# A depthwise convolution in split half-floats: input scaled by 2^-8, rounding left to the conversions, loops written out

## The chip, the cores and the metric

The kernel runs on one core of one Trainium2 chip. Five engines work side by side, each through its own list of instructions: TensorE (PE; its weight loads are shown apart as PEld), VectorE (DVE), ScalarE (ACT), GpSimd (POOL, unused here but for four constants) and SyncE (SP), which here only issues DMA transfers. They wait for one another on semaphores. The metric is the device time of one execution in microseconds (us), lower is better; the number that counts is the median of several runs.

## What is computed

The reference is a depthwise 3 x 3 convolution: 384 channels, 32 images of 56 x 56, every channel with its own nine weights, zero padding of one. The input is rounded down to a grid of 2^-16 and clipped; each weight is replaced by its sign times a power of two.

```python
def round_to_fixed(x):                       # FRAC_BITS = INT_BITS = 16
    delta = jnp.float32(2.0 ** (-FRAC_BITS))
    bound = jnp.float32(2.0 ** (INT_BITS - 1))
    q = jnp.clip(jnp.floor(x / delta) * delta, -bound, bound - 1)
    return x + jax.lax.stop_gradient(q - x)
...
xq = round_to_fixed(x)                       # x: (32, 384, 56, 56) float32
wq = round_power_of_2(weight)                # weight: (384, 1, 3, 3)
out = jax.lax.conv_general_dilated(xq, wq, window_strides=(1, 1), padding=((1, 1), (1, 1)),
                                   feature_group_count=C, dimension_numbers=('NCHW', 'OIHW', 'NCHW'))
```

## The kernel before

One channel's 32 images, padded, are laid out as one long line and cut into columns of 128 values. A tap of the convolution is then a shift along that line, and the nine taps of a channel are a banded matrix of 128 x 256, which PE multiplies with the columns: one half for a column, one for its neighbour. Three channels (`CH`) make a tile, `xb[:, i, :]`, 128 partitions x 2444 float32; there are 128 tiles, in 16 bodies of 8 (`STEP`).

Half-floats have too few bits for the input, so each tile is split into `hi` and `lo`, both float16, and PE multiplies both with the same bands and adds up: per channel 2 sides x 2 parts x 2 halves of 407 columns, so 24 matmuls a tile (line 349). The bands of the next body are built on PE as well (`build_bands`, line 330, four small matmuls a tile) and copied by ScalarE (line 201).

The steps of one tile, in order:

- SP loads it into one of 8 buffers `xb` (lines 144 and 156), as soon as the `lo` of the tile eight earlier is there.
- VectorE, `clip` (line 270): clamp to the range, in place.
- VectorE, `high_part` (line 279): add and subtract a large constant, so that `hi` is the input rounded coarsely.
- VectorE, `rest` (line 286): input minus a quarter step minus `hi`, in place. It reads two tensors.
- `floor` (line 294 on VectorE): add two constants, so that the float32 addition itself rounds to the grid. For tiles 2 and 6 of a body (`ON_ACT`) ScalarE does it instead, in two passes, lines 169 and 174; in the last body VectorE does all eight.
- ScalarE, `low_part` (line 186): subtract the constant again and write `lo`.
- PE, `convolve` (line 349), into three PSUM tensors `sums`, one for a channel.
- ScalarE, `evict` (line 194), three times, into one of 4 buffers `ob`.
- SP stores it (line 149).

The order is written by hand. VectorE works one tile ahead: `clip` of t + 1, `rest` of t, `high_part` of t + 1, `floor` of t. ScalarE takes `low_part` of t, then the three evictions of t - 1, then one copy of bands; where it floors, these five passes lie between its evictions. SP alternates: load of t + 8 once `lo` of t is there, store of t once its three evictions are there. The weights are quantised on VectorE in two pieces, the second behind tile 7 (`quantise_weights`, lines 247 to 264). The first body and the last are written out, the 14 between run in a hardware loop of two bodies a turn.

Of the kernel before, what the change touches and what calls it, by code (L numbers as in the profile page):

```python
# [7 lines left out]
ROW = W + 1  # L27
P = 128
# [5 lines left out]
assert IMAGE >= (H + 1) * ROW and IMAGE * B == OUT_BLOCKS * P  # L34
assert HALF <= 512
# [7 lines left out]
BODIES = TILES // STEP  # L43
LOOP = (BODIES - 2) // 2
# [8 lines left out]
HB, LB, OB = 4, 4, 4  # L53
PS = 3
ON_ACT = (2, 6)
ON_DVE = tuple(i for i in range(STEP) if i not in ON_ACT)
assert CH == PS and STEP % HB == STEP % LB == STEP % OB == 0
# [4 lines left out]
TO_GRID = 1.5 * 2.0 ** 7  # L62
QUARTER = GRID / 4
TO_HALF_GRID = 1.5 * 2.0 ** 6
HALF_TO_GRID = 48.0
assert 2 * GRID <= 2.0 ** -15 and 128 < TO_HALF_GRID + HALF_TO_GRID < 256
# [4 lines left out]
def conv_kernel(nc, x_dram, w_dram, ones_dram, spread_dram, out_dram):  # L71
# [4 lines left out]
    with ctx:  # L76
# [6 lines left out]
        xb = sb("xb", [P, STEP, TIN], fp32)  # L83
# [14 lines left out]
        x_in = [sem(f"x_in{i}") for i in range(STEP)]  # L98
# [6 lines left out]
        x_clipped = sem("x_clipped")  # L105
        hi_ready = sem("hi_ready")
        rest_ready = sem("rest_ready")
        floored = sem("floored")
        act_halved = sem("act_halved")
        act_floored = sem("act_floored")  # L110
# [8 lines left out]
        def bodies(eng, run):  # L119

            run(0, 0)
            with eng.Fori(0, LOOP) as k:
                run(k * 2 + 1, 1)
                run(k * 2 + 2, 0)
            run(BODIES - 1, (BODIES - 1) % 2)

        def is_first(body):
            return isinstance(body, int) and body == 0

        def is_last(body):  # L130
            return isinstance(body, int) and body == BODIES - 1

        def act_floors(body, i):
            return i in ON_ACT and not is_last(body)

        def dve_floors_upto(body, i):

            return body * len(ON_DVE) + (i + 1 if is_last(body) else ON_DVE.index(i) + 1)

        @block.sync  # L140
        def _(sp):
            sp.dma_start(w0[:, :], w_dram).then_inc(w_in, 16)
            for t in range(STEP):
                sp.dma_start(xb[:, t, :], x_dram[t * P:(t + 1) * P, :]).then_inc(x_in[t], 16)

            def store(t, i):

                sp.wait_ge(evicted, (t + 1) * CH)
                sp.dma_start(out_dram[bass.ds(t * P, P), :], ob[:, i % OB, :]).then_inc(stored[i % OB], 16)

            with sp.Fori(0, BODIES - 1) as body:
                for i in range(STEP):
                    t = body * STEP + i

                    sp.wait_ge(lo_ready, t + 1)
                    sp.dma_start(xb[:, i, :], x_dram[bass.ds((t + STEP) * P, P), :]).then_inc(x_in[i], 16)
                    store(t, i)
            for i in range(STEP):
                store((BODIES - 1) * STEP + i, i)

            for s in range(OB):
                sp.wait_ge(stored[s], 16 * (TILES // OB))

        @block.scalar
        def _(act):
            def half_round(body, i):

                act.wait_ge(rest_ready, body * STEP + i + 1)
                nc.scalar.activation(xb[:, i, :], xb[:, i, :], ACT.Copy, bias=TO_HALF_GRID).then_inc(act_halved, 1)  # L169

            def floor(body, i):

                act.wait_ge(act_halved, body * len(ON_ACT) + ON_ACT.index(i) + 1)
                nc.scalar.activation(xb[:, i, :], xb[:, i, :], ACT.Copy,  # L174
                                     bias=HALF_TO_GRID - QUARTER).then_inc(act_floored, 1)

            def low_part(body, i):

                if act_floors(body, i):
                    act.wait_ge(act_floored, body * len(ON_ACT) + ON_ACT.index(i) + 1)  # L180
                else:
                    act.wait_ge(floored, dve_floors_upto(body, i))  # L182
                if not (is_first(body) and i < LB):

                    act.wait_ge(sums_ready, (body * STEP + i + 1 - LB) * CH)
# [3 lines left out]
            def evict(body, i, c):  # L189
                if c == 0 and not (is_first(body) and i < OB):  # L190

                    act.wait_ge(stored[i % OB], (body * (STEP // OB) + i // OB) * 16)
                act.wait_ge(sums_ready, (body * STEP + i) * CH + c + 1)  # L193
                nc.scalar.activation(  # L194
                    ob[:, i % OB, c * OUT_BLOCKS:(c + 1) * OUT_BLOCKS].rearrange("p (h n) -> p h n", h=2),
                    sums[:, c % PS, :, 0:HALF], ACT.Copy).then_inc(evicted, 1)

            def evict_bands(group, parity, i):

                act.wait_ge(band_sums, group * STEP + i + 1)  # L200
                nc.scalar.activation(  # L201
                    bands[:, parity, :, i * BATCH:(i + 1) * BATCH].rearrange("p c (n j) -> p c n j", n=PRODUCTS),
                    band_ps[:, :, 0:JOIN * GROUP].rearrange("p n (j c) -> p c n j", c=GROUP),
                    ACT.Copy).then_inc(bands_ready, 1)


            act.dma_start(spread[:, :], spread_dram).then_inc(spread_in, 16)
            act.dma_start(ones[:, :], ones_dram).then_inc(ones_in, 16)
            for i in range(STEP):
                evict_bands(0, 0, i)  # L210

            def run(body, parity):
                for i in range(STEP):
                    before = (body, i - 1) if i > 0 else None if is_first(body) else (body - 1, STEP - 1)
                    if act_floors(body, i):

                        half_round(body, i)
                        evict(*before, 0)
                        floor(body, i)
                        evict(*before, 1)  # L220
                        low_part(body, i)
                        evict(*before, 2)
                    else:
                        low_part(body, i)
                        for c in range(CH if before else 0):
                            evict(*before, c)
                    if not is_last(body):
                        evict_bands(body + 1, 1 - parity, i)

            bodies(act, run)  # L230
            for c in range(CH):
                evict(BODIES - 1, STEP - 1, c)

        @block.vector
        def _(dve):
# [8 lines left out]
            def quantise_weights(some):  # L244
# [18 lines left out]
                for j in range(JOIN):  # L263
                    last = nc.vector.tensor_scalar(wd[:, j, some], p, spread[:, j:j + 1], None, ALU.mult)  # L264
                last.then_inc(wd_ready, 1)

            def clip(body, i):
                x = xb[:, i, :]
                dve.wait_ge(x_in[i], (body + 1) * 16)
                nc.vector.tensor_scalar(x, x, LOWEST, HIGHEST, ALU.max, ALU.min).then_inc(x_clipped, 1)  # L270

            def high_part(body, i):

                t = body * STEP + i
                dve.wait_ge(x_clipped, t + 1)
                if not (is_first(body) and i < HB):
# [5 lines left out]
            def rest(body, i):  # L282

                x = xb[:, i, :]
                dve.wait_ge(hi_ready, body * STEP + i + 1)
# [3 lines left out]
            def floor(body, i):  # L289


                x = xb[:, i, :]
# [7 lines left out]
            clip(0, 0)  # L300
            high_part(0, 0)

            def run(body, parity):

                for i in range(STEP):
                    ahead = (body, i + 1) if i + 1 < STEP else None if is_last(body) else (body + 1, 0)
                    if ahead:
                        clip(*ahead)
                    rest(body, i)
                    if ahead:  # L310
                        high_part(*ahead)
# [99 lines left out]
```

## Time and profile before

| | us |
|---|---|
| median of 3 runs | 868.08 (866.75 to 869.12) |
| the profiled execution | 864.5 |
| its span, first to last instruction | 862.7 |

A row of groups gives a line, an engine, an operation, what it writes and reads with shapes, how often, then the busy time and the mean of one, then the engine's idle time just before it and what ended it. A row of the timeline gives start, duration and instruction. A row of windows gives a stretch, each engine's busy time in it (with the number of instructions), the clock that PE was granted as a share of full speed, the DMA engines' share and the rate. Durations on one engine overlap by some 0.1 us, so the step from start to start is what the engine pays.

### The profile page before, as it was taken

The numbers are of one execution on the slowest core, as the hardware profiler recorded it, in microseconds if no ns is written. First come the engines' busy times: TensorE is split into PE (matmuls) and PEld (weight loads), VectorE is DVE, ScalarE is ACT, GpSimd is POOL, SyncE is SP. The second block draws the span as 40 slices with busy tenths as digits, with TensorE's granted clock in tenths as the row PEclk, the third lists the DMA queues.
The fourth block names the chain that finished last, engine by engine and source line by source line (L and its number), as shares of the span: only waits on it lengthen the run. The fifth ranks groups of instructions, "written<-read, shape, count | busy, mean of one in ns | idle before, by whom it ended". The sixth has DMA issues, their size and how long they took to land.

```text
span 862.7 us, 11030 instructions
## 1 busy us (share of the span) xinstructions
PE 659.0 (76%) x3584; PEld 360.8 (42%) x3584; DVE 822.2 (95%) x518; ACT 783.5 (91%) x701; POOL 0.2 (0%) x4
## 2 busy tenths in 40 slices
PE   3777877797777797777987777977778877779776
PEld 1344443454434454344544334543344444345333
DVE  8999999999999999999999999999999999999993
ACT  4898999989999999899989999999999989999976
POOL 0000000000000000000000000000000000000000
PEclk9899898989889988899989889988899889898999
DMA  9899999999999999999999999999999999999965
GB/s 371 321 353 374 353 382 390 389 368 396 382 384 375 386 387 371 381 371 386 384 372 385 391 389 368 386 382 385 372 366 393 382 367 389 394 377 371 390 269 232
DMA packets 37128, 320.55 MB, mean 372 GB/s; under 512 B 4204, under 2 KB 4348, under 8 KB 4348
## 3 DMA queue, kind: packets, MB, share of 16 engines
q1 hardware_dynamic: 36948, 320.34, 97.1%
q8 instruction: 7, 0.11, 0.1%
q10 hardware_dynamic: 168, 0.06, 0.0%
q14 instruction: 5, 0.04, 0.0%
HBM read 160.34 MB, written 160.04 MB: 371 GB/s over the span
## 4 chain that ended last, share of the span: by engine, by line
ACT 37%; PE 35%; issue 22%; DVE 3%; ACTq 1%; DMA 1%; DVEq 0%
PE sums L349 35%; ACT lo L186 12%; ACT ob L194 8%; ACT xb L174 8%; ACT bands L201 5%; ACT xb L169 4%; PE band_ps L330 1%; DVE hi L279 1%; DMA ones<-ones_rows 1%; DVE xb L270 1%; DVE xb L294 0%; ACTq L193 0%; DVE xb L286 0%; ACTq L182 0%; DVE wd L264 0%
## 5 line engine op out<-in xcount | busy, mean ns | idle before, releaser
L349 PE MATMUL sums<-hi,bands 128*128 128x407 f16 x1536 | 431.4, 365 | 183.7 <-ACT lo L186 160.4
L349 PE MATMUL sums<-lo,bands 128*128 128x407 f16 x1536 | 427.5, 363 | 0.0
L194 ACT ACTIVATE ob<-sums 128x814 f32<-128x814 f32 x384 | 323.4, 891 | 50.0 <-PE sums L349 49.9
L286 DVE SCALAR_TENSOR_TENSOR xb<-xb,hi 128x2444 f32<-128x2444 f32 x128 | 345.3, 2698 | 0.0
L186 ACT ACTIVATE lo<-xb 128x2444 f16<-128x2444 f32 x128 | 294.0, 2297 | 11.4 <-DVE xb L294 11.4
L349 PEld LDWEIGHTS sums<-hi,bands 128*128 128x128 f16 x1536 | 154.2, 105 | 319.5 <-issue 218.8
L349 PEld LDWEIGHTS sums<-lo,bands 128*128 128x128 f16 x1536 | 160.4, 104 | 140.8 <-issue 39.3
L279 DVE TENSOR_SCALAR hi<-xb 128x2444 f16<-128x2444 f32 x128 | 182.7, 1428 | 22.8 <-PE sums L349 22.2
L270 DVE TENSOR_SCALAR xb<-xb 128x2444 f32<-128x2444 f32 x128 | 182.6, 1427 | 0.4 <-DMA xb<-x_rows 0.4
L294 DVE TENSOR_SCALAR xb<-xb 128x2444 f32<-128x2444 f32 x98 | 139.8, 1427 | 0.0
L201 ACT ACTIVATE bands<-band_ps 128x768 f16<-128x768 f32 x128 | 109.7, 857 | 11.2 <-PE band_ps L330 11.2
L330 PE MATMUL band_ps<-wd,ones 72*128 (+1 forms) x512 | 66.2, 253 | 14.2 <-ACT bands L201 7.3
L174 ACT ACTIVATE xb<-xb 128x2444 f32<-128x2444 f32 x30 | 69.7, 2322 | 0.0
L169 ACT ACTIVATE xb<-xb 128x2444 f32<-128x2444 f32 x30 | 69.5, 2316 | 0.0
L330 PEld LDWEIGHTS band_ps<-wd,ones 72*128 72x128 f16 x512 | 47.0, 100 | 35.4 <-ACT bands L201 10.2
L264 DVE TENSOR_SCALAR wd<-wp,spread 72x48 f16<-72x48 f32 (+1 forms) x16 | 3.8, 310 | 0.1
L247 DVE TENSOR_SCALAR wa<-w 72x48 int32<-72x48 int32 (+1 forms) x2 | 0.5, 256 | 3.0 <-DMA w<-w_rows 3.0
L201 ACT ACT_TABLE_LOAD x1 | 1.3, 1283 | 1.7 <-PEq L400 1.7
L256 DVE SCALAR_TENSOR_TENSOR wa<-w,wg 72x48 f32<-72x48 f32 (+1 forms) x2 | 0.7, 354 | 0.1
L260 DVE TENSOR_TENSOR wp<-w,wa 72x48 f32<-72x48 f32 (+1 forms) x2 | 0.7, 354 | 0.1
L257 DVE TENSOR_TENSOR wg<-wa,wp 72x48 f32<-72x48 f32 (+1 forms) x2 | 0.7, 354 | 0.1
L259 DVE TENSOR_TENSOR wa<-wg,w 72x48 f32<-72x48 f32 (+1 forms) x2 | 0.7, 354 | 0.1
(9 smaller groups left out, 3.4 us busy)
## 6 DMA issues: line engine op xcount, KB each, us to landing
xb<-x_rows SPq DMA_DIRECT2D x128, 1222.0 KB, 10.2
out_rows<-ob SPq DMA_DIRECT2D x128, 1221.0 KB, 7.7
w<-w_rows SPq DMA_DIRECT2D x1, 108.0 KB
ones<-ones_rows ACTq DMA_DIRECT2D x1, 54.0 KB
spread<-spread_rows ACTq DMA_DIRECT2D x1, 2.2 KB
```

The costliest lines, as they stand in the source:

```text
L169: nc.scalar.activation(xb[:, i, :], xb[:, i, :], ACT.Copy, bias=TO_HALF_GRID).then_inc(act_halved, 1)
L174: nc.scalar.activation(xb[:, i, :], xb[:, i, :], ACT.Copy, bias=HALF_TO_GRID - QUARTER).then_inc(act_floored, 1)
L186: nc.scalar.activation(lo[:, i % LB, :], xb[:, i, :], ACT.Copy, bias=-(TO_HALF_GRID + HALF_TO_GRID)).then_inc(lo_ready, 1)
L194: nc.scalar.activation(ob[:, i % OB, c * OUT_BLOCKS:(c + 1) * OUT_BLOCKS].rearrange("p (h n) -> p h n", h=2), sums[:, c % PS, :, 0:HALF], ...
L201: nc.scalar.activation(bands[:, parity, :, i * BATCH:(i + 1) * BATCH].rearrange("p c (n j) -> p c n j", n=PRODUCTS), band_ps[:, :, 0:JOIN ...
L264: last = nc.vector.tensor_scalar(wd[:, j, some], p, spread[:, j:j + 1], None, ALU.mult)
L270: nc.vector.tensor_scalar(x, x, LOWEST, HIGHEST, ALU.max, ALU.min).then_inc(x_clipped, 1)
L279: nc.vector.tensor_scalar(hi[:, i % HB, :], xb[:, i, :], TO_GRID, TO_GRID, ALU.add, ALU.subtract).then_inc(hi_ready, 1)
L286: nc.vector.scalar_tensor_tensor(x, x, -QUARTER, hi[:, i % HB, :], ALU.add, ALU.subtract).then_inc(rest_ready, 1)
L294: nc.vector.tensor_scalar(x, x, TO_HALF_GRID, HALF_TO_GRID - QUARTER, ALU.add, ALU.add).then_inc(floored, 1)
L330: last = nc.tensor.matmul(band_ps[:, n, 0:JOIN * GROUP].rearrange("p (j c) -> p j c", c=GROUP), ones[:, at:at + P], wd[:, :, bass.ds(group ...
L349: last = nc.tensor.matmul(sums[:, c % PS, n, 0:HALF], band, parts[k][:, first:first + HALF], start=(side == 0 and k == 0), stop=(side == 1 ...
```

## The change

The half-float numbers get a unit of their own: the input is multiplied by 2^-8 (`UNIT`), the bands by 2^8. In that unit the grid is 2^-24, the smallest step that float16 has at all, so writing float16 rounds to the grid by itself.

- `clip` becomes `shift`: multiply by the unit, subtract a quarter step.
- `high_part` clamps to a limit and lets the float16 output do the rounding; one pass, as before.
- `rest` gives a constant plus `hi` minus the input, one pass with two inputs, as before.
- `floor` is gone, on VectorE and on ScalarE (lines 294, 169 and 174 of before).
- `low_part` multiplies by a factor just under -1 and adds a constant; ScalarE's output is the float16 `lo`.
- `clip_low` is new: VectorE clamps `lo` in place, float16 in and out, one pass of 2444 elements on every tile. PE now waits for it (`lo_ready`); the load of tile t + 8 waits for ScalarE's pass (`lo_made`).
- No engine has a loop any more; all 128 tiles are written out, and addresses and wait values are constants.

```diff
-HB, LB, OB = 4, 4, 4
+XB, HB, LB, OB = 8, 4, 4, 4
...
-            def floor(body, i):
-                x = xb[:, i, :]
-                dve.wait_ge(rest_ready, body * STEP + i + 1)
-                nc.vector.tensor_scalar(x, x, TO_HALF_GRID, HALF_TO_GRID - QUARTER, ALU.add,
-                                        ALU.add).then_inc(floored, 1)
+            def clip_low(t):
+                part = lo[:, t % LB, :]
+                dve.wait_ge(lo_made, t + 1)
+                nc.vector.tensor_scalar(part, part, LO_LOWEST, LO_HIGHEST, ALU.max, ALU.min).then_inc(lo_ready, 1)
...
-                nc.vector.tensor_scalar(x, x, LOWEST, HIGHEST, ALU.max, ALU.min).then_inc(x_clipped, 1)
+                nc.vector.tensor_scalar(x, x, UNIT, QUARTER, ALU.mult, ALU.subtract).then_inc(x_shifted, 1)
...
-                nc.vector.tensor_scalar(hi[:, i % HB, :], xb[:, i, :], TO_GRID, TO_GRID, ALU.add,
-                                        ALU.subtract).then_inc(hi_ready, 1)
+                nc.vector.tensor_scalar(hi[:, t % HB, :], xb[:, t % XB, :], -HI_LIMIT, HI_LIMIT, ALU.max,
+                                        ALU.min).then_inc(hi_ready, 1)
...
-                nc.vector.scalar_tensor_tensor(x, x, -QUARTER, hi[:, i % HB, :], ALU.add,
+                nc.vector.scalar_tensor_tensor(x, hi[:, t % HB, :], -TO_HALF_GRID, x, ALU.add,
                                                ALU.subtract).then_inc(rest_ready, 1)
...
-                nc.scalar.activation(lo[:, i % LB, :], xb[:, i, :], ACT.Copy,
-                                     bias=-(TO_HALF_GRID + HALF_TO_GRID)).then_inc(lo_ready, 1)
+                nc.scalar.activation(lo[:, t % LB, :], xb[:, t % XB, :], ACT.Copy,
+                                     scale=-BELOW_ONE, bias=-TO_HALF_GRID).then_inc(lo_made, 1)
...
+            for t in range(TILES):
+                if t + 1 < TILES:
+                    shift(t + 1)
+                rest(t)
+                if t + 1 < TILES:
+                    high_part(t + 1)
+                if t > 0:
+                    clip_low(t - 1)
+                if t == STEP - 1:
+                    quantise_weights(slice(EARLY, C))
+            clip_low(TILES - 1)
```

The order of the instructions shows where they went. VectorE in the first body of before, at tiles 1 to 4 (`xb<-xb` is `clip`, line 270, or `floor`, line 294; `hi<-xb` is `high_part`, `xb<-xb,hi` is `rest`):

```order
L279 TENSOR_SCALAR hi<-xb 128x2444
L294 TENSOR_SCALAR xb<-xb 128x2444
L270 TENSOR_SCALAR xb<-xb 128x2444
L286 SCALAR_TENSOR_TENSOR xb<-xb,hi 128x2444
L279 TENSOR_SCALAR hi<-xb 128x2444
L270 TENSOR_SCALAR xb<-xb 128x2444
```

And after the change, with `shift` on line 203, `rest` on 218, `high_part` on 211 and `clip_low` on 225:

```order
L203 TENSOR_SCALAR xb<-xb 128x2444
L218 SCALAR_TENSOR_TENSOR xb<-hi,xb 128x2444
L211 TENSOR_SCALAR hi<-xb 128x2444
L225 TENSOR_SCALAR lo<-lo 128x2444
L203 TENSOR_SCALAR xb<-xb 128x2444
L218 SCALAR_TENSOR_TENSOR xb<-hi,xb 128x2444
```

Where `floor` of tile t stood on most tiles, `clip_low` of tile t - 1 stands on all, behind ScalarE's pass.

ScalarE in the first body of before, around tile 6, which it floors (lines 169 and 174):

```order
L186 ACTIVATE lo<-xb 128x2444
L194 ACTIVATE ob<-sums 128x814 x3
L201 ACTIVATE bands<-band_ps 128x24x32
L169 ACTIVATE xb<-xb 128x2444
L194 ACTIVATE ob<-sums 128x814
L174 ACTIVATE xb<-xb 128x2444
L194 ACTIVATE ob<-sums 128x814
L186 ACTIVATE lo<-xb 128x2444
L194 ACTIVATE ob<-sums 128x814
```

And after the change, with what each waits for:

```order
L146 ACTIVATE bands<-band_ps 128x24x32 [waits band_sums]
L130 ACTIVATE lo<-xb 128x2444 [waits sums_ready,rest_ready]
L139 ACTIVATE ob<-sums 128x814 [waits sums_ready,stored1]
L139 ACTIVATE ob<-sums 128x814 [waits sums_ready] x2
L146 ACTIVATE bands<-band_ps 128x24x32 [waits band_sums]
```

All tiles have the same five passes now; the two of a floored tile are gone, and the evictions stand together again.

## Rows read from the trace of the kernel before

**Rows 1.** Page: the span, busy time and share of each engine, DMA queues.

```profile
span 862.7 us, 11030 instructions
...
PE 659.0 (76%) x3584; PEld 360.8 (42%) x3584; DVE 822.2 (95%) x518; ACT 783.5 (91%) x701; POOL 0.2 (0%) x4
...
q1 hardware_dynamic: 36948, 320.34, 97.1%
q8 instruction: 7, 0.11, 0.1%
```

**Rows 2.** Timeline of VectorE from 405 us: start, duration, instruction.

```profile
405.03 2.70 DVE L286 SCALAR_TENSOR_TENSOR xb<-xb,hi 128x2444 f32<-128x2444 f32 x1
407.65 1.43 DVE L279 TENSOR_SCALAR hi<-xb 128x2444 f16<-128x2444 f32 x1
408.99 1.43 DVE L294 TENSOR_SCALAR xb<-xb 128x2444 f32<-128x2444 f32 x1
410.33 1.43 DVE L270 TENSOR_SCALAR xb<-xb 128x2444 f32<-128x2444 f32 x1
```

**Rows 3.** Timeline of ScalarE from 390 us, one tile that VectorE floors.

```profile
390.50 2.25 ACT L186 ACTIVATE lo<-xb 128x2444 f16<-128x2444 f32 x1
392.63 2.33 ACT L194 ACTIVATE ob<-sums 128x814 f32<-128x814 f32 x3
394.82 0.85 ACT L201 ACTIVATE bands<-band_ps 128x768 f16<-128x768 f32 x1
395.51 2.28 ACT L186 ACTIVATE lo<-xb 128x2444 f16<-128x2444 f32 x1
```

**Rows 4.** Waits, whole span: who for whom, us in total, times, longest.

```profile
PE sums L349 <- ACT lo L186: 160.4, 30, 5.6
...
DVE hi L279 <- PE sums L349: 22.2, 19, 1.7
```

**Rows 5.** Groups by line and shape, whole span.

```profile
L286 DVE SCALAR_TENSOR_TENSOR xb<-xb,hi 128x2444 f32<-128x2444 f32 x128 | 345.3, 2698 | 0.0
...
L279 DVE TENSOR_SCALAR hi<-xb 128x2444 f16<-128x2444 f32 x128 | 182.7, 1428 | 22.8 <-PE sums L349 22.2
...
L169 ACT ACTIVATE xb<-xb 128x2444 f32<-128x2444 f32 x30 | 69.5, 2316 | 0.0
...
L247 DVE TENSOR_SCALAR wa<-w 72x336 int32<-72x336 int32 x1 | 0.3, 326 | 0.0
...
L247 DVE TENSOR_SCALAR wa<-w 72x48 int32<-72x48 int32 x1 | 0.2, 185 | 3.0 <-DMA w<-w_rows 3.0
```

**Rows 6.** Windows: busy by engine, granted clock, DMA share, GB/s.

```profile
4.00:28.00 24.00, 12.44 (x52) 6.26 (x53) 23.34 (x27) 12.29 (x12) 0.00 (x0) 1.00 1.01 424
100.00:800.00 700.00, 547.58 (x3005) 301.71 (x3003) 677.98 (x404) 657.58 (x588) 0.00 (x0) 0.89 1.00 381
401.20:407.20 6.00, 2.06 (x14) 1.15 (x12) 6.00 (x4) 6.00 (x5) 0.00 (x0) 0.95 1.01 397
421.10:433.50 12.40, 8.32 (x52) 4.63 (x49) 12.40 (x8) 12.40 (x12) 0.00 (x0) 1.00 1.00 392
435.90:447.60 11.70, 11.70 (x59) 6.29 (x58) 10.18 (x7) 9.52 (x10) 0.00 (x0) 0.79 0.98 367
```

**Rows 7.** The stores of line 149: issue first to last, landing; sizes from the page.

```profile
L149 SPq DMA_DIRECT2D out_rows<-ob x128: 332/351/366, 30.7 to 857.8; - x128
...
DMA to landing us min/median/max: 4.3/7.7/10.8
...
xb<-x_rows SPq DMA_DIRECT2D x128, 1222.0 KB, 10.2
out_rows<-ob SPq DMA_DIRECT2D x128, 1221.0 KB, 7.7
```

**Rows 8.** Timeline of VectorE: the second piece of the weights, first row, and `clip` after it.

```profile
60.99 0.33 DVE L247 TENSOR_SCALAR wa<-w 72x336 int32<-72x336 int32 x1
...
68.12 1.42 DVE L270 TENSOR_SCALAR xb<-xb 128x2444 f32<-128x2444 f32 x1
```

More of the change, by code:

```diff
@@ L52 @@
 ONES = 2 * P + P
-HB, LB, OB = 4, 4, 4
+XB, HB, LB, OB = 8, 4, 4, 4
 PS = 3
-ON_ACT = (2, 6)
-ON_DVE = tuple(i for i in range(STEP) if i not in ON_ACT)
-assert CH == PS and STEP % HB == STEP % LB == STEP % OB == 0
+MOVE = 1
+LAG = 1
+assert TILES % MOVE == 0 and MOVE < XB and MOVE < OB and JOIN * GROUP <= 512 // (PRODUCTS // 2)
 GRID = 2.0 ** -16
 LOWEST, HIGHEST = -2.0 ** 15, 2.0 ** 15 - 1
[L62 to L66, printed above, removed]
+UNIT = 2.0 ** -24 / GRID
+QUARTER = GRID / 4 * UNIT
+TO_HALF_GRID = 1.5 * 2.0 ** 6 * UNIT
+HI_LIMIT = 32752.0 * UNIT
+LO_LOWEST, LO_HIGHEST = LOWEST * UNIT + HI_LIMIT, HIGHEST * UNIT - HI_LIMIT
+BELOW_ONE = 1.0 - 2.0 ** -24
 SHIFT_MIN = -14
@@ L96, in conv_kernel @@
         band_ps = ctx.enter_context(nc.psum_tensor("band_ps", [P, PRODUCTS, 256], fp32))
-        x_in = [sem(f"x_in{i}") for i in range(STEP)]
+        x_in = [sem(f"x_in{i}") for i in range(XB)]
         w_in = sem("w_in")
@@ L117, in conv_kernel @@
         block = ctx.enter_context(nc.Block())
[L119 to L134, printed above, removed]
@@ L136, in dve_floors_upto, with load @@
-        def dve_floors_upto(body, i):
-            return body * len(ON_DVE) + (i + 1 if is_last(body) else ON_DVE.index(i) + 1)
         @block.sync
         def _(sp):
-            sp.dma_start(w0[:, :], w_dram).then_inc(w_in, 16)
[L143 to L159, printed above, removed]
+            def load(t):
+                sp.dma_start(xb[:, t % XB, :], x_dram[t * P:(t + 1) * P, :]).then_inc(x_in[t % XB], 16)
@@ new lines, in store @@
+            def store(t):
+                sp.wait_ge(evicted, (t + 1) * CH)
+                sp.dma_start(out_dram[t * P:(t + 1) * P, :], ob[:, t % OB, :]).then_inc(stored[t % OB], 16)
+            sp.dma_start(w0[:, :], w_dram).then_inc(w_in, 16)
+            for t in range(XB):
+                load(t)
+            for first in range(0, TILES, MOVE):
+                for t in range(first, first + MOVE):
+                    if t + XB < TILES:
+                        sp.wait_ge(lo_made, t + 1)
+                        load(t + XB)
+                for t in range(first, first + MOVE):
+                    store(t)
@@ L189, in evict, with low_part @@
[L189 to L198, printed above, removed]
+            def low_part(t):
+                act.wait_ge(rest_ready, t + 1)
+                if t >= LB:
+                    act.wait_ge(sums_ready, (t + 1 - LB) * CH)
+                nc.scalar.activation(lo[:, t % LB, :], xb[:, t % XB, :], ACT.Copy,
+                                     scale=-BELOW_ONE, bias=-TO_HALF_GRID).then_inc(lo_made, 1)
@@ new lines, in evict, with evict_bands @@
+            def evict(t):
+                if t >= OB:
+                    act.wait_ge(stored[t % OB], t // OB * 16)
+                for c in range(CH):
+                    act.wait_ge(sums_ready, t * CH + c + 1)
+                    nc.scalar.activation(
+                        ob[:, t % OB, c * OUT_BLOCKS:(c + 1) * OUT_BLOCKS].rearrange("p (h n) -> p h n", h=2),
+                        sums[:, (t * CH + c) % PS, :, 0:HALF], ACT.Copy).then_inc(evicted, 1)
+            def evict_bands(group, i):
@@ L209, in _ @@
             for i in range(STEP):
[L210 to L232, printed above, removed]
+                evict_bands(0, i)
+            for t in range(TILES):
+                low_part(t)
+                if t >= LAG:
+                    evict(t - LAG)
+                if t // STEP + 1 < GROUPS:
+                    evict_bands(t // STEP + 1, t % STEP)
+            for t in range(TILES - LAG, TILES):
+                evict(t)
         @block.vector
@@ L263, in quantise_weights @@
                 for j in range(JOIN):
-                    last = nc.vector.tensor_scalar(wd[:, j, some], p, spread[:, j:j + 1], None, ALU.mult)
+                    last = nc.vector.tensor_scalar(wd[:, j, some], p, spread[:, j:j + 1], 1 / UNIT, ALU.mult,
+                                                   ALU.mult)
                 last.then_inc(wd_ready, 1)
-            def clip(body, i):
-                x = xb[:, i, :]
-                dve.wait_ge(x_in[i], (body + 1) * 16)
-                nc.vector.tensor_scalar(x, x, LOWEST, HIGHEST, ALU.max, ALU.min).then_inc(x_clipped, 1)
@@ L298, in _ @@
+            def clip_low(t):
+                part = lo[:, t % LB, :]
+                dve.wait_ge(lo_made, t + 1)
+                nc.vector.tensor_scalar(part, part, LO_LOWEST, LO_HIGHEST, ALU.max, ALU.min).then_inc(lo_ready, 1)
             dve.wait_ge(w_in, 16)
             quantise_weights(slice(0, EARLY))
[L300 to L311, printed above, removed]
-                    if not act_floors(body, i):
-                        floor(body, i)
-                    if is_first(body) and i == STEP - 1:
-                        quantise_weights(slice(EARLY, C))
@@ L318, in _ @@
-            bodies(dve, run)
+            shift(0)
+            high_part(0)
+            for t in range(TILES):
+                if t + 1 < TILES:
[8 more added lines that the diff above has]
+            clip_low(TILES - 1)
         @block.tensor
@@ L322, in build_bands @@
             def build_bands(group, i):
-                if not (is_first(group) and i == 0):
+                if group > 0 or i > 0:
                     pe.wait_ge(bands_ready, group * STEP + i)
@@ L331, in build_bands, with convolve @@
                         band_ps[:, n, 0:JOIN * GROUP].rearrange("p (j c) -> p j c", c=GROUP),
-                        ones[:, at:at + P], wd[:, :, bass.ds(group * GROUP, GROUP)], start=True, stop=True)
+                        ones[:, at:at + P], wd[:, :, group * GROUP:(group + 1) * GROUP], start=True, stop=True)
                 last.then_inc(band_sums, 1)
+            def convolve(t, c):
+                channel = t * CH + c
+                if channel >= PS:
+                    pe.wait_ge(evicted, channel + 1 - PS)
+                parts = hi[:, t % HB, :], lo[:, t % LB, :]
+                for side in range(2):
+                    band = bands[:, t // STEP % 2, t % STEP * CH + c, side * P:(side + 1) * P]
+                    for k in range(2):
+                        for n in range(2):
+                            first = c * OUT_BLOCKS + n * HALF + (1 - side)
+                            last = nc.tensor.matmul(sums[:, channel % PS, n, 0:HALF], band,
+                                                    parts[k][:, first:first + HALF],
+                                                    start=(side == 0 and k == 0), stop=(side == 1 and k == 1))
+                last.then_inc(sums_ready, 1)
             pe.wait_ge(ones_in, 16)
@@ L339, in _ @@
                 build_bands(0, i)
-            def convolve(parity, i, c):
-                parts = hi[:, i % HB, :], lo[:, i % LB, :]
-                for side in range(2):
-                    band = bands[:, parity, i * CH + c, side * P:(side + 1) * P]
-                    for k in range(2):
-                        for n in range(2):
-                            first = c * OUT_BLOCKS + n * HALF + (1 - side)
-                            last = nc.tensor.matmul(sums[:, c % PS, n, 0:HALF], band, parts[k][:, first:first + HALF],
-                                                    start=(side == 0 and k == 0), stop=(side == 1 and k == 1))
-                last.then_inc(sums_ready, 1)
-            def run(body, parity):
-                pe.wait_ge(bands_ready, (body + 1) * STEP)
-                for i in range(STEP):
-                    t = body * STEP + i
-                    if not is_last(body):
-                        build_bands(body + 1, i)
-                    pe.wait_ge(hi_ready, t + 1)
-                    pe.wait_ge(lo_ready, t + 1)
-                    for c in range(CH):
-                        if not (is_first(body) and i * CH + c < PS):
-                            pe.wait_ge(evicted, t * CH + c + 1 - PS)
-                        convolve(parity, i, c)
-                if is_first(body):
-                    pe.wait_ge(wd_ready, 2)
-            bodies(pe, run)
+            for t in range(TILES):
+                if t % STEP == 0:
+                    pe.wait_ge(bands_ready, (t // STEP + 1) * STEP)
+                if t // STEP + 1 < GROUPS:
+                    if t == STEP:
+                        pe.wait_ge(wd_ready, 2)
+                    build_bands(t // STEP + 1, t % STEP)
+                pe.wait_ge(hi_ready, t + 1)
+                pe.wait_ge(lo_ready, t + 1)
+                for c in range(CH):
+                    convolve(t, c)
 def kernel(x, L0_conv_weight):
```

49 lines of the change are left out of this document (16 added, 33 removed).

## Prediction

> **What bounds the kernel now.** I read the busy shares first. PE is busy 659.0 us of 862.7, or 5.15 us for each of the 128 tiles; the transfers of SP's queue take 97.1% of the DMA engines' time [rows 1]. The same row gives VectorE 95% and ScalarE 91%, so four resources stand close together and the pace has to come from the order of the work. Along one tile's path (load, VectorE's four passes, ScalarE's `lo`, PE, ScalarE's `ob`, store) the timelines give the step from one start to the next, which is what an engine really pays, as neighbours overlap. VectorE: a pass with one input steps 1.34 us, `rest` (two inputs) 2.62 us [rows 2]. ScalarE: `lo` 2.13, three evictions 2.19, `bands` 0.69, together 5.01 us a tile [rows 3]. The third reading is the waits: PE waits 30 times, 160.4 us in all, for `lo` from ScalarE, and VectorE waits 22.2 us for PE [rows 4]. Thirty is also the number of tiles that ScalarE floors itself with two more passes [rows 5]; those tiles send PE idle and, behind it, VectorE. That is the loop that sets today's pace. The transfers are the fourth reading: 381 GB/s from 100 to 800 us at a DMA share of 1.00 [rows 6]. A load and a store are 1222.0 + 1221 KB, so 2.50 MB, and 2.50 MB at 381 GB/s is 6.57 us: that is the pace of a tile in the middle. No engine waits for a load or a store in more than a trace, but there is little air in the queue.
>
> **What the change does, part by part.**
>
> VectorE, removed: `floor` on 98 of the 128 tiles. Its own work per tile is now 2 x 1.34 + 2.62 + (98/128) x 1.34 = 6.33 us [rows 2, 5]. `clip` becomes `shift`, the clamp goes into `high_part`, `rest` swaps its inputs: same operations, same sizes, so the same 1.34, 1.34 and 2.62, in all 5.30 us.
>
> VectorE, added: `clip_low`, a one-input pass over 2444 half-floats on every tile. No row of before reads a 16-bit tensor in one. Its upper bound is the nearest row, `hi` (read as f32, written as f16): a step of 1.34. For the lower bound I look at what such a pass pays for: it takes 1428 ns where the two-input one takes 2698 [rows 5], so it takes in two words of 4 bytes per beat and the smaller output of `hi` saves nothing against its sibling; time goes by words read. Half-floats are half the words. The fixed part comes from 48 and 336 elements at 185 and 326 ns: 0.49 ns an element and 161 ns fixed [rows 5]. Half of 1428 - 161 is 634, with the fixed part 795 ns, and with the same overlap of 0.09 a step of 0.71. Between 0.71 and 1.34 I take 0.71, because the source is what differs. So VectorE needs 6.01 us a tile, or 6.64 at the upper bound.
>
> The Trainium skill, in "VectorE: DVE Perf Modes", the perf-mode tier table, says that a one-source pass with 16-bit operands in SBUF runs at four elements a cycle, 2048 of them in 693 ns. An estimate from that page for 2444 is some 0.8 us, with which the sum stays as it is; by the row of `hi` it would be the slow rival below.
>
> ScalarE, removed: two passes of about 2.1 us on 30 tiles [rows 3, 5], with them PE's 160.4 us of waits. `lo` takes a scale besides its bias, one pass as before. ScalarE falls to 5.01 us a tile and is no bound; PE's 5.15 us, which include its stretches at a lower clock, are none either.
>
> The moved wait: PE now waits for `clip_low`, which waits for ScalarE's `lo` and stands on VectorE behind `shift`, `rest` and `high_part` of later tiles. `rest` of a tile ends 3.96 us into its turn; its `clip_low` is at 5.30 us of the next, 7.3 us later, and `lo` needs 2.13 of that. ScalarE starts it after the evictions and `bands` of the tile before, which leaves about 3 us of air. Queued behind a late `clip_low` would be `shift` and `rest`; I cost this at nothing in steady state. At the start, `lo` of tile 0 has no earlier work to hide behind: plus 0.7 us.
>
> Loops written out: the address arithmetic of SP and the register steps of ScalarE and PE go; they lie between waits, and VectorE's rows follow one another with no gap today [rows 2]: nothing. Code grows from 32 tiles' worth to 128. The code queue moves 0.11 MB now [rows 1]; four times that is about 0.3 MB more, 1 us of transfers, hidden or not. SP's order (load of t + 8, then store of t) is unchanged.
>
> What is late next: the DMA engines. VectorE asks for 2.50 MB every 6.01 us, 416 GB/s. Loads alone ran at 424 GB/s, the mixed middle at 381 [rows 6]. But 381 is an average over stretches in which the queue had just run empty (367) and stretches in which two or more transfers were queued (392, 397) [rows 6]. With the queue never empty I take 395: 6.33 us a tile, between 5.90 (424) and 6.57 (381).
>
> **The sum.** The span is the first store's issue at 30.7 us, 127 intervals between stores, and 4.9 us behind the last at 857.8 [rows 7]. After the change the first is at 31.4. The second `quantise_weights` holds VectorE 7.1 us once [rows 8]; VectorE being the pace there, it is paid. While the queue fills, VectorE's 6.01 rules: it fills by 0.32 us a tile. A store lands in 7.7 us (median) [rows 7]; with four `ob` buffers and 2.2 us of evictions it may take 4 x 6.3 - 2.2 = 23 us before ScalarE waits, so 15 us, and some 2 us that the pause gives back, fill in 53 tiles. Then 65 tiles at 6.33. The last 9 stores have no loads beside them: 6.01 again. 31.4 + 7.1 + 53 x 6.01 + 65 x 6.33 + 9 x 6.01 + 4.9 = 827 us. The profiled execution took 864.5 us with a span of 862.7; 1.8 us more give 829. Its 864.5 lies 0.4% under the median of the runs, 868.08, so in terms of that median I say **832 us**.
>
> **The rivals.**
>
> (a) The DMA engines keep up, as with loads alone (424). For it: in the stretches with a queue the rate rises. Against: no mixed stretch shown comes near 416. VectorE then sets every interval: 31.4 + 7.1 + 127 x 6.01 + 4.9 = 807, in the median's terms 812.
>
> (b) Slower: `clip_low` takes a 1.34 step because the engine gives 16-bit sources no more than f32 ones. For it: the `hi` row, the nearest by form. Against: the argument by words read. VectorE paces at 6.64: 31.4 + 0.6 + 7.1 + 127 x 6.64 + 4.9 = 887, in the median's terms 893. The point from which the change loses: 887 - 862.7 is 24 us, 0.19 a tile, so a step of 1.15.
>
> (c) The DMA engines have nothing left: 381 is their mixed rate, for the share reads 1.00. Then the queue fills in 17 / 0.56 = 30 tiles and 6.57 a tile follows for 88: 31.4 + 7.1 + 30 x 6.01 + 88 x 6.57 + 9 x 6.01 + 4.9 = 856, in the median's terms 861; where the queue gives less room, up to today's time. For it: the share. Against: the 392 to 397. The Trainium skill, "DMA: Bandwidth & Descriptors", Bandwidth, states that between HBM and SBUF the HBM side binds at about 358 GB/s. By that rule the queue's 320.34 MB [rows 1] would need 895 us, and the trace disagrees with 381 and 424; it speaks for the kind of (c), not for its size.
>
> (d) Code of a straight program comes late: some 21 more packets like today's 7 [rows 1]. If PE waited for each as long as a store's median landing, 7.7 us, that is 160 us; today none of the 7 shows as a wait. A small chance, on the slow side.
>
> **How the numbers follow.** My forecast (815 to 848) 0.55; (a) 800 to 815, 0.17; (c) 848 to 868, 0.14, a quarter of it within 0.3% of 868, which is about what a measurement can tell from no change; (b) 0.10; (d) 0.04. Faster is 0.55 + 0.17 + 0.11 = 0.83, same 0.03, slower 0.10 + 0.04 = 0.14. The range that leaves out (b), (d) and the ends of (a) and (c) is 804 to 866.
>
> **What would show it.** `clip_low`'s row: mean 0.8 us (or 1.43: rival b). ScalarE's evictions waiting for stores landing, and landings of 15 us or more: the DMA pace, my forecast; VectorE without gaps and store intervals of 6.01: rival (a). The DMA rate over the middle: 395 against 381. PE's waits for ScalarE gone and the granted clock up from 0.89 [rows 6]. The forecast is wrong if VectorE shows gaps before `clip_low` for `lo`, or if PE waits with nothing named.

## The result and the profile after

| | before | after |
|---|---|---|
| median, us | 867.53 (866.75 to 869.12, 4 runs) | 801.95 (801.86 to 803.04, 4 runs) |
| profiled execution, us | 864.5 | 801.87 |
| its span, us | 862.7 | 800.1 |

The ratio is 0.9237 (95% interval 0.9226 to 0.9248): 7.6% faster. The forecast was 832; the time lies 2 us under the lower end of the range and where rival (a) put it: the transfers keep up and VectorE sets the pace.

The page after, its counterpart to [rows 1] and the chain of waits:

```profile
span 800.1 us, 9165 instructions
...
PE 603.5 (75%) x3584; PEld 338.8 (42%) x3584; DVE 778.9 (97%) x548; ACT 676.3 (85%) x641; POOL 0.2 (0%) x4
...
q1 hardware_dynamic: 36948, 320.34, 97.5%
q8 instruction: 28, 0.46, 0.2%
...
DVE 86%; issue 9%; PE 2%; ACT 1%; DMA 1%; ACTq 0%
```

VectorE holds 86% of the chain. ScalarE fell from 783.5 to 676.3 us and PE from 659.0 to 603.5. SP's queue reads 97.5%, where before it read 97.1%, although the same 320.34 MB now go in 62.6 us less. The number that warned of the transfers did not move.

VectorE's timeline, the counterpart to [rows 2] (start, duration, instruction):

```profile
400.96 1.42 DVE L211 TENSOR_SCALAR hi<-xb 128x2444 f16<-128x2444 f32 x1
402.30 0.79 DVE L225 TENSOR_SCALAR lo<-lo 128x2444 f16<-128x2444 f16 x1
403.01 1.43 DVE L203 TENSOR_SCALAR xb<-xb 128x2444 f32<-128x2444 f32 x1
404.35 2.69 DVE L218 SCALAR_TENSOR_TENSOR xb<-hi,xb 128x2444 f32<-128x2444 f16 x1
406.96 1.42 DVE L211 TENSOR_SCALAR hi<-xb 128x2444 f16<-128x2444 f32 x1
```

From `hi` to `hi` it is 6.00 us, without a gap, and `clip_low` takes a step of 0.71 of them. Its group over the whole span, with the waits after (who for whom, us in total, times, longest), the counterparts to [rows 5] and [rows 4]:

```profile
L225 DVE TENSOR_SCALAR lo<-lo 128x2444 f16<-128x2444 f16 x128 | 101.0, 789 | 6.6 <-ACT lo L130 6.6
```

```profile
PE sums L271 <- DVE hi L211: 172.2, 122, 8.5
ACT ob L139 <- PE sums L271: 100.6, 255, 2.9
...
DVE lo L225 <- ACT lo L130: 6.6, 2, 4.2
...
DVE xb L203 <- DMA xb<-x_rows: 0.2, 1, 0.2
```

PE's 160.4 us for ScalarE are gone. In their place PE waits 122 times, 1.4 us on average, and that costs nothing: it waits for the engine that sets the pace. The row names `hi`, but the release is that of `clip_low`: the timeline of PE has it start at 403.19 us, 0.1 us behind `clip_low`'s end and 0.8 behind `hi`'s:

```profile
403.19 0.51 PE L271 MATMUL sums<-hi,bands 128*128 128x407 f16 x2 [1.35 <-DVE hi L211]
```

VectorE itself waits for ScalarE twice, once at the start and once behind the last tile.

The windows from 100 to 700 us (busy time of each engine, granted clock, DMA share, GB/s), the counterpart to [rows 6]:

```profile
100.00:700.00 600.00, 465.43 (x2800) 262.93 (x2799) 600.00 (x401) 526.38 (x500) 0.00 (x0) 1.00 1.01 419
```

VectorE is busy all 600 us. PE's granted clock is 1.00, the level of 2.4 GHz, where it was 0.89: 0.89 is a mean over stretches at both levels (in before, pairs of matmuls start every 0.68 us from 436 to 440 us and every 0.35 from 441 on). The thirty long idle stretches of PE are gone; whether they alone held the clock down was not tested. The rate is 419 GB/s where it was 381, at the same share of 1.0.

The stores, the counterpart to [rows 7]:

```profile
L105 SPq DMA_DIRECT2D out_rows<-ob x128: 332/344/347, 31.1 to 795.0; - x128
...
DMA to landing us min/median/max: 4.4/12.3/14.7
```

The mean interval of the stores is (795.0 - 31.1) / 127 = 6.015 us, and 5.1 us lie behind the last. Landing, the time from a transfer's issue to its end, takes longer than before (median 12.3 against 7.7) and is at most 14.7 us: the queue gets longer, but no engine waits for a store.

### The profile page after: what moved, and what is told of

It is laid out like the page before. It is cut to its first block, busy times and chain, and to the rows that moved or that the text cites. A ratio compares the mean times of both kernels' runs of the same rounds, so it can differ in the third digit from the quotient of the medians.

```text
span 800.1 us, 9165 instructions
## 1 busy us (share of the span) xinstructions
PE 603.5 (75%) x3584; PEld 338.8 (42%) x3584; DVE 778.9 (97%) x548; ACT 676.3 (85%) x641; POOL 0.2 (0%) x4
## 3 DMA queue, kind: packets, MB, share of 16 engines
q1 hardware_dynamic: 36948, 320.34, 97.5%
## 4 chain that ended last, share of the span: by engine, by line
DVE 86%; issue 9%; PE 2%; ACT 1%; DMA 1%; ACTq 0%
DVE xb L218 41%; DVE xb L203 22%; DVE hi L211 21%; PE sums L271 2%; DVE lo L225 1%; PE band_ps L254 1%; ACT bands L146 1%; DMA ones<-ones_rows 1%; DVE wd L195 0%; ACT lo L130 0%; ACT ob L139 0%; ACTq L152 0%; DVE wg L181 0%; DVE wa L187 0%; DVE wg L182 0%
## 5 line engine op out<-in xcount | busy, mean ns | idle before, releaser
L271 PE MATMUL sums<-hi,bands 128*128 128x407 f16 x1536 | 392.7, 337 | 176.2 <-DVE hi L211 172.2
L271 PE MATMUL sums<-lo,bands 128*128 128x407 f16 x1536 | 392.8, 337 | 0.0
L218 DVE SCALAR_TENSOR_TENSOR xb<-hi,xb 128x2444 f32<-128x2444 f16 x128 | 344.9, 2695 | 0.0
L130 ACT ACTIVATE lo<-xb 128x2444 f16<-128x2444 f32 x128 | 287.1, 2243 | 5.1 <-DVE xb L218 5.1
L271 PEld LDWEIGHTS sums<-hi,bands 128*128 128x128 f16 x1536 | 141.8, 97 | 301.2 <-DVE hi L211 197.3
L271 PEld LDWEIGHTS sums<-lo,bands 128*128 128x128 f16 x1536 | 150.1, 98 | 118.2 <-issue 1.9
L203 DVE TENSOR_SCALAR xb<-xb 128x2444 f32<-128x2444 f32 x128 | 182.3, 1424 | 0.2 <-DMA xb<-x_rows 0.2
L146 ACT ACTIVATE bands<-band_ps 128x768 f16<-128x768 f32 x128 | 103.3, 807 | 11.3 <-PE band_ps L254 11.3
L225 DVE TENSOR_SCALAR lo<-lo 128x2444 f16<-128x2444 f16 x128 | 101.0, 789 | 6.6 <-ACT lo L130 6.6
L254 PE MATMUL band_ps<-wd,ones 72*128 72x192 f16 x512 | 66.1, 253 | 14.3 <-ACT bands L146 7.3
L254 PEld LDWEIGHTS band_ps<-wd,ones 72*128 72x128 f16 x512 | 47.0, 100 | 35.5 <-ACT bands L146 10.2
## 6 DMA issues: line engine op xcount, KB each, us to landing
xb<-x_rows SPq DMA_DIRECT2D x128, 1222.0 KB, 14.8
out_rows<-ob SPq DMA_DIRECT2D x128, 1221.0 KB, 12.3
```

The lines of the kernel that those rows point to most:

```text
L130: nc.scalar.activation(lo[:, t % LB, :], xb[:, t % XB, :], ACT.Copy, scale=-BELOW_ONE, bias=-TO_HALF_GRID).then_inc(lo_made, 1)
L146: nc.scalar.activation(bands[:, group % 2, :, i * BATCH:(i + 1) * BATCH].rearrange("p c (n j) -> p c n j", n=PRODUCTS), band_ps[:, :, 0:JO ...
L203: nc.vector.tensor_scalar(x, x, UNIT, QUARTER, ALU.mult, ALU.subtract).then_inc(x_shifted, 1)
L218: nc.vector.scalar_tensor_tensor(x, hi[:, t % HB, :], -TO_HALF_GRID, x, ALU.add, ALU.subtract).then_inc(rest_ready, 1)
L225: nc.vector.tensor_scalar(part, part, LO_LOWEST, LO_HIGHEST, ALU.max, ALU.min).then_inc(lo_ready, 1)
L254: last = nc.tensor.matmul(band_ps[:, n, 0:JOIN * GROUP].rearrange("p (j c) -> p j c", c=GROUP), ones[:, at:at + P], wd[:, :, group * GROUP ...
```

## The experiments

Seven kernels were run; the ratios are against the kernel before on the same chip. The DMA share and rate are those of 100 to 700 us, the landings are medians for a load and for a store.

| | median, us | ratio (95%) | share, GB/s | PE clock | landing, us |
|---|---|---|---|---|---|
| before | 867.5 to 868.6 | 1 | 1.00, 382 | 0.89 | 10.2, 7.7 |
| after | 801.95 | 0.9237 | 1.01, 419 | 1.00 | 14.8, 12.3 |
| e1, old arithmetic, straight | 863.60 | 0.9940 (0.9919 to 0.9962) | 0.99, 383 | 0.89 | 10.9, 7.7 |
| e2, old, all floors on VectorE | 879.87 | 1.0136 (1.0116 to 1.0155) | 1.00, 377 | 0.94 | 10.2, 7.1 |
| e3, new arithmetic, loops | 802.31 | 0.9242 (0.9224 to 0.9260) | 1.01, 418 | 1.00 | 13.9, 11.9 |
| e4, after without `clip_low` | 782.94 | 0.9021 (0.8998 to 0.9044) | 1.01, 422 | 1.00 | 24.2, 21.7 |
| e5, `clip_low` twice | 908.26 | 1.0465 (1.0443 to 1.0486) | 0.97, 367 | 0.87 | 10.7, 6.8 |
| e6, some `shift` on ScalarE | 791.40 | 0.9118 (0.9098 to 0.9138) | 1.01, 422 | 1.00 | 22.8, 20.5 |
| e7, old, no `clip`, floors on VectorE | 784.89 | 0.9053 (0.9027 to 0.9079) | 1.01, 423 | 0.99 | 23.6, 21.6 |

The question was why the same transfers ran at 381 GB/s before and at 419 after, with a share of 1.0 both times. The first theory: before, the thirty floored tiles bunched the requests, so the queue ran short at times, and even requests go faster. The second: transfers whose addresses a loop computes are slower, so the straight program brought the rate. The third: the float32 passes of `floor` slow the transfers. The fourth was put up after e1 to e4: 381 was what the engines asked for, and the share reads 1.0 long before the transfers are at their limit.

**e1: the old arithmetic as a straight program.**

```diff
-            run(0, 0)
-            with eng.Fori(0, LOOP) as k:
-                run(k * 2 + 1, 1)
-                run(k * 2 + 2, 0)
-            run(BODIES - 1, (BODIES - 1) % 2)
+            for body in range(BODIES):
+                run(body, body % 2)
...
-            with sp.Fori(0, BODIES - 1) as body:
+            for body in range(BODIES - 1):
```

> The old arithmetic, written out as a straight program; nothing else. Theory one (uneven requests: in the kernel before, the two tiles of eight that ScalarE floors send out loads and stores at gaps of 5 and 9 us, and packets take longer after each gap): time within 0.5% of before, DMA share 1.00 at 381 GB/s as before. Theory two (loops and computed addresses make transfers slower): the same pace, but the DMA share falls towards 0.91 at the same rate. Theory three (the extra float32 passes load the on-chip memory and slow the packets): as theory one. If writing out saved engine time by itself: 1% or more faster.

Its median is 0.6% lower, just outside the 0.5% expected, and the rate stays at 383 GB/s. Its waits hold 150.8 us of PE for ScalarE's `lo`, 29 times, nearly [rows 4]. The two profiled executions have spans of 863.3 and 862.7 us, so the traces don't show the 5 us by which the medians differ; their cause stays open.

**e2: the old kernel with every floor on VectorE**, which spaces the requests evenly.

```diff
-ON_ACT = (2, 6)
+ON_ACT = ()
```

> The old kernel in its loops, but VectorE floors all tiles (ON_ACT empty). VectorE then needs 2.62 + 3 x 1.34 = 6.64 us a tile and sets an even pace under every theory: 31 + 7 + 127 x 6.64 + 5 = 886 us. Theory one (uneven requests): DMA share falls to 0.90, because 2.50 MB per 6.64 us is 377 GB/s and even requests are carried at 420 per full share. Theories two (loops) and three (float32 passes): the share stays at 0.98 to 1.00 for the same 377 GB/s.

The windows of e2 from 100 to 700 us:

```profile
100.00:700.00 600.00, 456.21 (x2534) 247.78 (x2535) 600.00 (x363) 466.01 (x453) 0.00 (x0) 0.94 1.00 377
```

The requests are even: the timeline of SP has stores at 400.50, 407.12 and 413.75 us. VectorE is busy all 600 us at 6.63 a tile, and 2.50 MB in 6.63 us is 377 GB/s. The first theory falls, as it had the share at 0.90. And the share reads 1.00 at a rate that VectorE sets alone. The time, 879.87, is 6 us under the sum expected; its stores show the short steps at the start and the end that are taken apart for after, under rival (a) below.

**e3: the new arithmetic in the old loops.**

```diff
-ON_ACT = (2, 6)
+ON_ACT = ()
...
-                    sp.wait_ge(lo_ready, t + 1)
+                    sp.wait_ge(lo_made, t + 1)
...
-                    if not act_floors(body, i):
-                        floor(body, i)
+                    if i > 0:
+                        clip_low(body, i - 1)
+                    elif not is_first(body):
+                        clip_low(body - 1, STEP - 1)
```

> The new arithmetic in the old loops, so half of the change. Theories one and three: 800 to 806 us, 419 GB/s at a share of 1.01, VectorE without gaps at 6.00 us a tile. Theory two (loops slow the transfers): the DMA engines hold at 381 to 395 GB/s, stores land late, ScalarE waits for them, 825 to 860 us.

```profile
100.00:700.00 600.00, 466.69 (x2800) 261.78 (x2799) 600.00 (x401) 526.62 (x501) 0.00 (x0) 1.00 1.01 418
```

These windows of e3 are those of after, and so is the time (802.31 against 801.95). The second theory falls: the straight program is worth nothing here. The page of waits agrees with the reading above on `clip_low`: here PE's wait is put down to `lo` of VectorE, with 151.8 us in 113 waits.

**e4: after without `clip_low`.** It leaves out the clamp of `lo`, so VectorE needs 5.30 us a tile, where the highest transfer rate of [rows 6], 424 GB/s, allows 5.90.

```diff
-                if t > 0:
-                    clip_low(t - 1)
...
-            clip_low(TILES - 1)
```

> The changed kernel without clip_low; PE waits for ScalarE's lo directly. Left out is the clamp of lo. VectorE needs 5.30 us a tile, ScalarE 5.01. If the DMA engines are full at about 424 GB/s (theory: the changed kernel runs at 99% of what they can do), the pace becomes 2.50 MB / 424 GB/s = 5.90 us and the time 785 to 793 us, with ScalarE waiting for stores. If they can do more, 5.30 us a tile: 31 + 7 + 127 x 5.30 + 5 = 716 us. If 395 GB/s is what they can sustain with a full queue (the prediction's term): 825 us or more.

Windows, then waits, then stores of e4:

```profile
100.00:700.00 600.00, 468.54 (x2809) 264.43 (x2807) 545.38 (x306) 516.62 (x502) 0.00 (x0) 1.00 1.01 422
```

```profile
ACT ob L139 <- DMA out_rows<-ob: 93.7, 103, 1.7
DVE xb L203 <- DMA xb<-x_rows: 60.6, 93, 1.4
```

```profile
L105 SPq DMA_DIRECT2D out_rows<-ob x128: 332/343/347, 30.8 to 776.0; - x128
...
DMA to landing us min/median/max: 5.2/21.7/22.6
```

Here at last the transfers are the limit: ScalarE waits for stores 103 times, VectorE for loads 93 times, VectorE is idle for 54.6 of the 600 us, and a store takes 21.7 us to land. This is the picture that the prediction had drawn for after. The rate in it is 422 GB/s, 5.93 us a tile, and the share reads 1.01, where it reads 1.00 at 377. The time, 782.94, is 2 us under the range expected for transfers at 424.

**e5: `clip_low` twice.** The result stays as it is; VectorE gets one more step.

```diff
+                nc.vector.tensor_scalar(part, part, LO_LOWEST, LO_HIGHEST, ALU.max, ALU.min).then_inc(lo_once, 1)
+                dve.wait_ge(lo_once, t + 1)
                 nc.vector.tensor_scalar(part, part, LO_LOWEST, LO_HIGHEST, ALU.max, ALU.min).then_inc(lo_ready, 1)
```

> The changed kernel with clip_low run twice on every tile. If VectorE sets the pace (the changed kernel's reading), each of 128 tiles costs one step of 0.70 us more: 802 + 90 = 892 us; if transfers set it, less. The pace is then 6.71 us, 373 GB/s, even, with no float32 floor in it. Theory three (the float32 floor passes slowed the packets of the kernel before): DMA share falls to 0.89. Theory four (the share is elastic: with a short queue the packets themselves take longer, so it reads 1.00 at any demand near this): share 0.98 to 1.00 at 373 GB/s.

VectorE's timeline in e5, and the windows from 100 to 700 us:

```profile
406.12 0.79 DVE L226 TENSOR_SCALAR lo<-lo 128x2444 f16<-128x2444 f16 x1
406.94 0.80 DVE L228 TENSOR_SCALAR lo<-lo 128x2444 f16<-128x2444 f16 x1
407.65 1.42 DVE L204 TENSOR_SCALAR xb<-xb 128x2444 f32<-128x2444 f32 x1
```

```profile
100.00:700.00 600.00, 482.16 (x2456) 254.42 (x2457) 597.04 (x439) 462.57 (x440) 0.00 (x0) 0.87 0.97 367
```

It is 908, where steps of 0.70 us would have given 892. The second pass waits for the one just ahead of it on its own engine, and the step between these two is 0.82 us; the next pass, which needs neither, follows after 0.71. So the tile takes 6.84 us (`clip_low` at 399.28 and 406.12) where it took 6.00, and 127 x 0.83 = 105 us are nearly the 106 that were added. So VectorE sets the time step by step. With the requests down to 367 GB/s the share is still 0.97, and no `floor` is in the kernel: that speaks against the third theory.

**e7: the old arithmetic without `clip`, floors on VectorE.** It leaves out the clamp of the input, so VectorE has four float32 steps, 5.30 us a tile, `floor` among them on every tile.

```diff
-ON_ACT = (2, 6)
+ON_ACT = ()
...
-            def clip(body, i):
-                x = xb[:, i, :]
-                dve.wait_ge(x_in[i], (body + 1) * 16)
-                nc.vector.tensor_scalar(x, x, LOWEST, HIGHEST, ALU.max, ALU.min).then_inc(x_clipped, 1)
...
-                    if ahead:
-                        clip(*ahead)
```

> The old arithmetic in the old loops, all floors on VectorE, without clip. Left out is the clamp of the input. VectorE needs 2.62 + 2 x 1.34 = 5.30 us a tile, as without clip_low, but a float32 floor pass stands on every tile. Theory three (float32 floor passes slow the packets): 381 to 395 GB/s, 825 us or more. Theory four (elastic share; with a full queue the packets are short whatever the arithmetic): 420 GB/s and more, 780 to 790 us. That would also mean that the half-float arithmetic is not needed for speed as such, only one pass less of 1.34 us.

```profile
100.00:700.00 600.00, 472.44 (x2816) 264.50 (x2814) 545.47 (x307) 518.08 (x505) 0.00 (x0) 0.99 1.01 423
```

```profile
ACT ob L194 <- DMA out_rows<-ob: 91.8, 99, 1.9
```

These are the windows and the largest wait for the transfers in e7. The third theory falls: with a float32 `floor` on every tile the transfers reach 423 GB/s, once VectorE asks for it. e4 and e7 are alike, with other arithmetic and other loops. The fourth theory stands.

**e6: after, with `shift` of every fourth tile on ScalarE**, from tile 10 on. VectorE's mean falls to 6.00 - 1.34 / 4 = 5.67 us, below the 5.93 of the transfers; nothing is left out.

```diff
+SHIFT_ON_ACT = tuple(t for t in range(STEP, TILES) if t % 4 == 2)
...
+            def shift(t):
+                x = xb[:, t % XB, :]
+                act.wait_ge(x_in[t % XB], (t // XB + 1) * 16)
+                nc.scalar.activation(x, x, ACT.Copy, scale=UNIT, bias=-QUARTER).then_inc(act_shifted, 1)
...
+                if t + 2 in SHIFT_ON_ACT:
+                    shift(t + 2)
                 low_part(t)
...
-                if t + 1 < TILES:
+                if t + 1 in SHIFT_ON_DVE:
                     shift(t + 1)
```

> The changed kernel with shift of every fourth tile moved to ScalarE. VectorE falls to 6.00 - 1.34 / 4 = 5.67 us a tile, ScalarE rises to 5.01 + 2.13 / 4 = 5.54, the DMA engines need 2.50 MB / 422 GB/s = 5.92. If the transfers are the next limit at 422 GB/s: 783 to 791 us, with late stores and loads. If ScalarE, being taken by a shift, hands over lo too late: VectorE waits before clip_low and the time stays at 795 to 810.

Windows of e6, then waits:

```profile
20.00:120.00 100.00, 76.02 (x428) 41.98 (x428) 95.47 (x78) 85.02 (x80) 0.00 (x0) 0.95 0.93 363
...
```

```profile
100.00:700.00 600.00, 472.32 (x2840) 266.92 (x2838) 577.97 (x382) 571.57 (x534) 0.00 (x0) 1.00 1.01 422
```

```profile
ACT ob L147 <- DMA out_rows<-ob: 29.0, 39, 1.5
DVE lo L238 <- ACT lo L138: 23.9, 32, 4.2
...
DVE hi L224 <- ACT xb L130: 9.0, 16, 1.2
```

At 791.40 it is faster than both kernels, by 1.3% against after, and 0.4 us above the range expected for transfers as the limit. VectorE waits for ScalarE 48 times, 32.9 us in all, so the other outcome, ScalarE late, is there in part. It doesn't set the pace from 100 us on, where the rate is the 422 GB/s of e4. What e6 lacks to e4 lies at the start: from 20 to 120 us it moves 363 GB/s where e4 moves 402, which is 3.9 MB, or 9 us at 422 GB/s, and the medians differ by 8.5.

## Why the prediction was wrong

**The step that failed** is the one headed "What is late next: the DMA engines", in its sentence "With the queue never empty I take 395: 6.33 us". The runs have 422 to 423 GB/s with the queue full, 5.91 to 5.93 us a tile (e4, e7), which is just under VectorE's 6.00. So the transfers don't set the pace, no store makes ScalarE wait, and the 65 tiles at 6.33 cost 6.00 each: 21 us of the forecast's surplus.

The error was to take a rate for a capacity. The windows of [rows 6] with 392 and 397 GB/s were stretches in which the engines asked for that much: VectorE and ScalarE are busy throughout both (6.00 of 6.00 us, 12.40 of 12.40). Their share of 1.00 seemed to say that no more would go. e2 shows a share of 1.00 at 377 GB/s, with VectorE busy throughout and SP's requests spaced by it. The only row of before in which the queue was certainly full was 424, at the start, where eight loads are issued at once. The prediction put it aside as loads alone. Mixed loads and stores run within 0.5% of it.

The Trainium skill, "DMA: Bandwidth & Descriptors", Bandwidth, was read only by its sentence on the HBM side, 358 GB/s. The same section of the Trainium skill measures 425 GB/s for loads of 16 MB and says that its table is for a core whose neighbour is idle; the Trainium skill, "HBM Reference", Specifications, says that each core gets about 358 when both stream. The rows agree: 424 before, 422 to 423 in e4 and e7. An estimate by the 425 of "DMA: Bandwidth & Descriptors" in the Trainium skill is 5.89 us a tile, under VectorE's 6.01, which points to rival (a). And the Trainium skill, "Perfetto Trace Analysis", Identifying the Most-Contended Engine, advises against judging DMA by how long its engines are occupied; the 0.97 at 367 and 1.01 at 423 GB/s agree.

**The chances** followed from that step: rival (a) had 0.17. It was the case, and its argument against ("no mixed stretch shown comes near 416") was the same misreading.

**Rival (a)'s own sum** gave 807 for the span and 812 in the median's terms; measured were 800.1 and 801.95, some 10 us less. Three microseconds of this are the step to the median, which has no counterpart after (801.87 and 801.95). The other 7 are in the 127 steps: one is the 6.01 for 6.00, and nearly 6 belong to the pause for the weights, which I charged in full beside 127 full steps. It is there (stores at 65.08 and 79.56 us, 14.5 apart, the next 5.05 later), but the ends make up for most of it. SP's stores at the start, at 31.11, 36.15, 41.20 and 47.06 us:

```profile
31.11 0.35 SPq L105 DMA_DIRECT2D out_rows<-ob  x1
...
36.15 0.34 SPq L105 DMA_DIRECT2D out_rows<-ob  x1
...
41.20 0.34 SPq L105 DMA_DIRECT2D out_rows<-ob  x1
...
47.06 0.34 SPq L105 DMA_DIRECT2D out_rows<-ob  x1
...
768.68 26.68 SPq L105 DMA_DIRECT2D out_rows<-ob  x6
```

The first steps are 5.04, 5.05 and 5.86, as the first store was late: the timeline of PE has a pair of matmuls every 0.68 us up to 27.9 us and every 0.35 from then on, and tile 0 falls into the slow stretch. The last five are 5.3 on average, as VectorE has no `shift` and no `high_part` ahead of the last tile. Start and end give back 2.1 and 3.7 us. These 7, the 3 and the 21 of the failed step are, within 1 us, the 30 us by which the forecast was high.

**Right, by the rows:**

- `clip_low`: a step of 0.71 and a mean of 789 ns, where the prediction had 0.71 and 795. Rival (b) is out. The estimate of 0.8 us from the Trainium skill, "VectorE: DVE Perf Modes", the perf-mode tier table, agrees with the 789 ns, here with float16 and two operations in the pass.
- VectorE at 6.00 us a tile, forecast 6.01, without gaps, and store intervals of 6.015: the signs that the prediction had named for rival (a).
- The moved wait: VectorE has 2 waits for `lo`, 6.6 us in all, none in steady state.
- PE's waits for ScalarE gone, the clock up from 0.89 to 1.00. In e5's four runs the granted clock was 0.88, 0.99, 0.99 and 0.96 and the time 907.2 to 909.0, which didn't follow it: PE's clock set no time there.
- The straight program: nothing, by e3 against after (with the old arithmetic, e1, 0.6%). The code queue has 28 packets, 21 more, as estimated for rival (d), and VectorE shows no gap.
- The forecast's picture of transfers at their limit (stores late, ScalarE waiting, landings over 15 us) is right as a picture: it is e4, at 422.

What made the change faster is thus VectorE's sum. Before, it was 6.33 us and 22.2 / 128 = 0.17 of waits for PE [rows 4], together 6.50, and the stores' mean interval was (857.8 - 30.7) / 127 = 6.51 [rows 7]; after, it is 6.00 and no waits. e2 and e7 bear that out from the old arithmetic: 6.64 us a step gives 880, 5.30 gives 785, with the transfers as the bound.

## What to carry to other kernels

A DMA share of 1.0, as this kernel shows at 377 GB/s, doesn't say that no more would go: take the capacity from a stretch in which many requests were queued, and call the transfers the bound only where engines wait for them and landings grow until the buffers stop them. Then add up the pace of each engine step by step from the timeline, and the largest sum is the forecast. To find the next limit, take one step out of the engine that paces, as e4 does: it shows in one run how much there is to win.

## Unexpected

- The share of the DMA engines is elastic: 0.97 at 367 GB/s, 1.00 at 377 and at 382, 1.01 at 418 to 423. Per byte the packets of the same transfers took some 10% longer at 367 (0.97 / 367 against 1.01 / 422), where landings are shorter and so fewer transfers are queued; why is left open.
- A VectorE pass that waits for the pass just ahead on its own engine starts 0.82 us after it, one that doesn't 0.71 (e5, passes of 0.79). The Trainium skill, "VectorE: DVE Perf Modes", The DRAIN you can't avoid, measures the same time for eight copies with a semaphore after each as for eight with one behind the last, and says that the semaphore costs nothing extra there. In e5 the wait for the pass ahead, whose result it needs, costs 0.11 us.
- Loads and stores together reach 422 to 423 GB/s on this core, loads alone 424.
